# Later key norms in the node attention; eight exp buffers, paired value products and two-part projections in the causal attention

## The diff under test

In the nodes the norm of the second projection of a unit is issued at iteration 7 instead of 6, except in units with `qt == 3` that also project keys (there the second is a query projection). In section "l" the exp tiles go to eight buffers in `slots` 1, which is free in this section, instead of four in `att`. TensorE takes value products (and diagonal sums) only at even iterations, two tiles at a time, tiles `i-4` and `i-3`; the quad sum goes from `i-3` to `i-5`. A projection is issued in two parts of four products at iterations `at` and `at+1`, its norm at `at+3` (was `at+4`); VectorE evicts it one iteration earlier and takes its maximum one iteration earlier. The rows of the unit before (logarithm and reciprocal on ScalarE) come after tile 3 instead of 2, and VectorE's `finish` of a unit comes six iterations after the unit's last tile. One wait is added in `quad_part`, for the sum before that reads `tre[:, 2048:3072]`.

```diff
+    def ltile(i):
+        return sl(1, (i % 8) * 1024, 1024)
...
@@ tensor_program, attention_l
-                a = att[:, (i % 4) * 1024:(i % 4 + 1) * 1024]
+                a = ltile(i)
...
-                for at in (i, i - 1, i - 2, i - 4):
+                for at in (i - 0, i - 1, i - 3,):
...
-                    c0, c1 = {at: (0, 3), at + 1: (3, 6), at + 2: (6, 8), at + 4: (0, 0)}[i]
+                    c0, c1 = {0: (0, 4), 1: (4, 8), 3: (0, 0)}[i - at]
                     if kind == "q":
-                        if i == at + 4:
+                        if i == at + 3:
...
-            for i in range(-1, n + 3):
-                if 0 <= i - 2 < n:
-                    values(i - 2)
-                if 0 <= i - 3 < n and not is_diag(*seq[i - 3]) and seq[i - 3][1] % 4 == 3:
-                    quad_sum(i - 3)
-                if 0 <= i - 2 < n and is_diag(*seq[i - 2]):
-                    diagonal_sum(i - 2)
+            for i in range(-1, n + 6):
+                old = [k for k in (i - 4, i - 3) if 0 <= k < n and i % 2 == 0]
+                for k in old:
+                    values(k)
+                if i % 2 == 0 and 0 <= i - 5 < n and not is_diag(*seq[i - 5]) and seq[i - 5][1] % 4 == 3:
+                    quad_sum(i - 5)
+                for k in old:
+                    if is_diag(*seq[k]):
+                        diagonal_sum(k)
                 if i + 1 < n:
                     scores(i + 1)
                 if i >= 0:
@@ tensor_program, attention, beside (nodes)
-                    if kind != "F" and p == (4, 6)[n_th]:
+                    if kind != "F" and p == ((4, 6) if u[2] == 3 and makes_k(u) else (4, 7))[n_th]:
                         norm(kind, u, n_th == 1)
@@ scalar_program, attention
-                if i >= 4:
-                    u4, p4 = seq[i - 4]
+                lag = 8 if tag == "l" else 4
+                if i >= lag:
+                    u4, p4 = seq[i - lag]
...
-                a = att[:, (i % 4) * 1024:(i % 4 + 1) * 1024]
+                a = ltile(i) if tag == "l" else att[:, (i % 4) * 1024:(i % 4 + 1) * 1024]
...
-                if prev is not None and p == (2 if tag == "l" else 3):
+                if prev is not None and p == (3 if tag == "l" else 3):
                     rows(prev)
@@ vector_program, attention_l
-                    trd.tell(v.tensor_tensor(quad(g), tile(i - 1), tile(i), ALU.add), seq[i])
+                    trd.tell(v.tensor_tensor(quad(g), ltile(i - 1), ltile(i), ALU.add), seq[i])
                     return
-                trd.tell(v.tensor_tensor(tre[:, 2048:3072], tile(i - 1), tile(i), ALU.add), seq[i])
+                if g >= 1:
+                    v.wait_ge(prd.sem, prd[quads[g - 1]])
+                trd.tell(v.tensor_tensor(tre[:, 2048:3072], ltile(i - 1), ltile(i), ALU.add), seq[i])
...
+            ends = {seq.index((u, 4 * u[2] + 3)): u for u in units[:-1]}
             for i in range(n + 2):
-                if i >= 3 and i - 3 in starts:
-                    kind, h, b = starts[i - 3]
+                if i >= 2 and i - 2 in starts:
+                    kind, h, b = starts[i - 2]
...
-                if i >= 5 and i - 5 in starts:
-                    kind, h, b = starts[i - 5]
+                if i >= 4 and i - 4 in starts:
+                    kind, h, b = starts[i - 4]
...
-                if i < n and seq[i][1] == 3 and before_unit(seq[i][0]) is not None:
-                    finish(before_unit(seq[i][0]))
+                if 0 <= i - 6 < n and i - 6 in ends:
+                    finish(ends[i - 6])
```

More of the change, by code:

```diff
@@ L1301, in mask @@
                 off = (p - 4 * u[2]) * 128
-                a = tile(i)
+                a = ltile(i)
                 dch.mark(dch.n)
```

## The computation

```python
def attention(x):                        # the kernel's section "l": 16 heads of 64, T = 2048, D = 1024
    q, k, v = heads(x @ Wq + bq), heads(x @ Wk + bk), heads(x @ Wv + bv)
    att = softmax(where(causal, q @ k.T / 8, -inf))
    return layernorm((att @ v) @ Wo + bo)

def nodes(x):                            # the kernel's sections 0 to 5: 8 heads of 128
    for c in range(6):
        q = ew[c, 0] * (node[c-1] @ We[eq] + be[eq])
        k = ew[c, 1] * (node[ik] @ We[ek] + be[ek])
        v = ew[c, 2] * (node[iv] @ We[ev] + be[ev])
        o = softmax((q @ Wq[c]) (k @ Wk[c]).T / sqrt(128)) (v @ Wv[c]) @ Wo[c]
        node[c] = act_w[c] * o + q
    return layernorm(node[5])

xn = layernorm(x)
out = x + attention(xn) * silu(nodes(xn))
```

## Baseline

| what | value |
|---|---|
| median of 3 runs | 4463.46 us (4462.44 to 4464.3) |
| profiled execution: time, span | 4461.73 us, 4460.2 us |
| spans of the cores | 4453.6 to 4460.2 us |
| TensorE (matmul) busy | 4041.4 us, 91% |
| VectorE, ScalarE busy | 2626.7 us (59%), 2459.1 us (55%) |
| chain that ended last | PE 76%, DVE 15%, issue 5%, ACT 3% |
| causal attention, 128 to 606 us: PE, DVE, ACT busy | 395.79, 282.02, 335.20 us of 478 |
| its granted TensorE clock | 0.93 |
| node attention, 2870 to 3020 us: PE, DVE, ACT busy | 139.05, 111.30, 111.95 us of 150 |
| its granted TensorE clock | 1.00 |

### One profiled run, no edit

The page is one execution under the profiler, slowest core; times in us unless marked ns, Lnnn a source line. Parts: engine busy times, 40 slices in busy tenths (PEclk is TensorE's granted clock), DMA queues, the critical chain, the costliest instruction groups (busy, mean ns, idle before and its releaser), DMA issues.

```text
span 4460.2 us, 64826 instructions; the slowest of 8 cores (4453.6 to 4460.2 us)
## 1 busy us (share of the span) xinstructions
PE 4041.4 (91%) x18981; PEld 1698.0 (38%) x18981; DVE 2626.7 (59%) x4514; ACT 2459.1 (55%) x2585; POOL 153.0 (3%) x177
## 2 busy tenths in 40 slices
PE   7888899999899999999998999999999999999983
PEld 3222234334344334443343443343443334433331
DVE  4566642677723777426777237776257774267767
ACT  3676653667705767306678017675136773067763
POOL 1000000000000000000000000000000000000003
PEclk9999999999999999999999999999999999999996
DMA  6200115103143002353021351021340032300014
GB/s 138 38 1 1 20 34 86 29 14 49 25 83 50 15 20 43 84 87 44 15 52 24 95 77 31 15 49 22 70 65 14 20 81 60 54 6 8 3 34 160
DMA packets 190851, 202.46 MB, mean 45 GB/s; under 512 B 131910, under 2 KB 132086, under 8 KB 189944
## 3 DMA queue, kind: packets, MB, share of 16 engines
q0 software_dynamic: 45520, 91.24, 14.3%
q1 hardware_dynamic: 144768, 106.98, 8.9%
q10 hardware_dynamic: 232, 0.10, 0.0%
HBM read 234.98 MB, written 54.53 MB: 65 GB/s over the span
## 4 chain that ended last, share of the span: by engine, by line
PE 76%; DVE 15%; issue 5%; ACT 3%; DVEq 1%; DMA 0%; ACTq 0%; POOLq 0%; POOL 0%
PE pt L575 14%; PE pt L551 11%; PE pt L771 10%; PE pt L789 10%; PE pt L497 10%; PE pt L489 9%; PE pt L861 3%; DVE kh L1250 3%; DVE qh L1240 3%; PE pt L582 2%; ACT att L1009 2%; DVE bnc L1274 1%; DVE sqb L1252 1%; PE pt L666 1%; PE pt L643 1%
## 5 line engine op out<-in xcount | busy, mean ns | idle before, releaser
L1009 ACT ACTIVATE att<-pt,negM 128x1024 bf16<-128x1024 f32 (+1 forms) x1856 | 1990.6, 1089 | 813.7 <-PE pt L771 508.7
L771 PE MATMUL pt<-qh,kh 128*128 128x512 bf16 x3072 | 914.3, 379 | 41.9 <-ACT att L1009 37.3
L789 PE MATMUL pt<-att,slots 128*128 128x512 bf16 x3072 | 914.2, 379 | 7.4 <-issue 4.5
L1340 DVE TENSOR_TENSOR tre<-att 128x1024 bf16<-128x1024 bf16 x768 | 526.1, 685 | 63.6 <-ACT att L1009 58.6
L489 PE MATMUL pt<-slots,wx 128*128 128x512 bf16 x1792 | 497.4, 381 | 29.0 <-DVE bnc L1274 11.0
L771 PEld LDWEIGHTS pt<-qh,kh 128*128 128x128 bf16 x3072 | 291.7, 98 | 431.6 <-issue 103.4
L497 PE MATMUL pt<-slots,ksl 128*128 128x512 bf16 x1536 | 414.3, 378 | 27.6 <-DVE qh L1240 11.2
L1343 DVE TENSOR_TENSOR tre<-tre 128x1024 bf16<-128x1024 bf16 x576 | 398.9, 692 | 62.3 <-DVE tre L1340 2.7
L789 PEld LDWEIGHTS pt<-att,slots 128*128 128x128 bf16 x3072 | 296.8, 97 | 358.9 <-issue 19.8
L954 ACT ACTIVATE slots<-pt,beT 128x1024 bf16<-128x1024 f32 x56 | 62.4, 1114 | 505.7 <-PE pt L575 505.7
L575 PE MATMUL pt<-slots,wv 128*128 128x512 bf16 x1536 | 333.0, 379 | 0.0
(11 more groups left out here) (169 smaller groups left out, 3480.5 us busy)
## 6 DMA issues: line engine op xcount, KB each, us to landing
slots<-n_sp SPq DMA_DIRECT2D x40, 512.0 KB, 15.8
wv<-fWe POOLq DMA_DIRECT2D x24, 512.0 KB, 20.3
wx<-fWq POOLq DMA_DIRECT2D x24, 512.0 KB, 11.6
wu<-fWv POOLq DMA_DIRECT2D x24, 512.0 KB, 16.2
wu<-fWo POOLq DMA_DIRECT2D x24, 512.0 KB, 12.4
n_sp<-slots SPq DMA_DIRECT2D x24, 512.0 KB, 2.6
wek_sp<-fWe POOLq DMA_DIRECT2D x5, 2048.0 KB, 31.2
wv<-fWk POOLq DMA_DIRECT2D x20, 512.0 KB, 11.5
```

Source lines behind the costliest of these rows:

```text
L771: m = t.matmul(out[:, r * 512:(r + 1) * 512], kh[:, hb * T + kc * 128:hb * T + (kc + 1) * 128], qbuf(u), start=True, stop=True)
L789: m = t.matmul(pO[ui % 2], sl(Aof[tag], kc * 1024 + h * 128, 128), a[:, r * 512:(r + 1) * 512], start=(kc == 0), stop=(kc == 15))
L1009: exd.tell(s.activation(a, src, AF.Exp, bias=negM[:, nm:nm + 1], scale=0.125 if tag == "l" else 1.0), (u, p))
L1340: trd.tell(v.tensor_tensor(part if k else whole, tile(i - 1), tile(i), ALU.add), seq[i])
```

## A guess before measuring

TensorE was taken to bound both places, busy 139.05 of 150 us in a node's attention and 395.79 of 478 us in the causal one. Gains of 68 + 40 = 108 us from 4463.5 gave about 4355 us, range 4312 to 4415.

## On the chip

The kernel now needs 2.9% less time.

The changed kernel took 4336.11 and 4337.11 us, against 4463.36 us before: a ratio of 0.9709 (95% interval 0.966 to 0.9758), 127 us faster. The forecast was 4355 us, range 4312 to 4415.

The account below looks back on a forecast made before the run.

Parts of the forecast that it names:

- that the wait would go: Nodes: the key norm's wait for squared keys, 85.3 us over 126 times, goes with one iteration more; 68 us counted.
- where the rest goes: Nodes: ScalarE, busy 112 of 150 us, takes some back as longer waits of scores on exponentials, now 35.9 us.
- That moving the norm would not make VectorE late: Nodes: VectorE reads the key norm only 1.4 us after it was issued, so the delay costs it nothing.
- 40 us forecast: Causal attention: of 57 us of waits for masks and for the projections' bank, 40 us counted as gained.
- The order of the two waits: Causal attention: value products wait 33.9 us for masks, projections at least 23.1 us for maxima; both waits were to go.
- The clock: Causal part runs at a granted 0.93, nodes at 1.00; a clock change was named only as the way to lose.
- Pairs: Causal attention: paired value products make TensorE's load lumpy against two score tiles; ScalarE, 335 us busy of 478, shows.
- The adverse case: Nodes: denser work lowers the clock to 0.97, costing about 115 us, time 4470 us; chance of slower 0.03.

## Review

### Why the forecast held, and which of its terms were off

**The main cause.** Of the 127 us, about 62 come from the nodes, where the norm of the keys is issued one iteration later: that edit alone took the kernel from 4463.9 to 4402 us. About 65 come from the causal attention, and most of that from one thing: the norm of a projection goes out one iteration earlier, so that VectorE has taken its maximum from the bank before the next projection wants the bank. In a kernel with the whole change but single value products, that norm and its maximum were put back to their old place, and nothing else: it took 4395 us instead of 4340. The edit that goes with it, projections in two parts instead of three, gains nothing without it: with the norm at its old place, two parts are 12 us slower than three.

**Nodes: that the wait would go was right, its worth a little high.** TensorE had stood 85.3 us, 126 times, until VectorE had squared the keys. All of it vanished, as one more iteration of score and value products covers the squaring. The forecast counted 68 us; 62 us arrived (60 by the stretch). The step that was off is where the rest goes. It was to go to ScalarE, as longer waits of the scores on the exponentials, 35.9 us before. With the norm issued later alone those waits grew by 1 us in the list, and by 8 us in delays too short to be listed. More went to VectorE: TensorE now comes earlier to other things that VectorE has to finish. The first product of the next node's weights waits 0.31 us, 60 times (18 us), until the keys are evicted from the bank, which the standing norm had covered; the row sums come 0.21 us late 58 times (12 us). Another 3 us went to half clock. That moving the norm would not make VectorE late was right: the squares were followed by tile sums before the maximum in both kernels.

**Causal attention: 40 us forecast, about 65 measured; this is the term that was mis-sized,** in three ways.

1. The order of the two waits. The forecast gave the larger share to the value products waiting 33.9 us for VectorE's masks, and 23.1 us to the projections waiting for their bank. With value products later alone (with the eight buffers, and the later logarithm and reciprocal of the unit before) the gain was 19 us (4402 to 4383), since the wait for the bank rose from 28 to 43 us: TensorE arrived earlier at the same maximum, which stood in VectorE's queue behind the tile sums. The projections' own change, two parts and the earlier norm, gave 31 us alone (4402 to 4370), and 43 us once the mask waits were gone (4383 to 4340).
2. The clock. The forecast took the granted 0.93 of the causal part as given, and used the clock only as a way to lose. It was part of the price of the waits. In the kernel with value products later alone, TensorE stood 1.83 us for the bank; the granted clock of the 4 us after that was 0.65, and three products took 1.46 us instead of 0.82. With projections in two parts but the norm at its old place it stood 1.93 us, a stretch of 4 us behind that had 0.50, and four products took 1.89 us instead of 1.04. At 1.2 instead of 2.4 GHz twice the missing share runs at half speed: 2 x 0.07 x 482.6 = 68 us before and 2 x 0.02 x 415.8 = 17 us after, which is 51 us at half speed less, or up to 25 us of time by the rounded clocks. Not every long wait had this price: in the kernel with value products later alone, 12 of 23 waits of 1.5 us or more passed at full clock. The Trainium skill, "TensorE: Matmul & The Clock Gate", section "HAM oscillation — how this bites in real kernels", describes the same pattern for waits on DMA of about 3 to 5 us: the array idles between bursts, and the next burst runs cold. The traces here agree in kind, with VectorE in the place of the DMA, but the waits are shorter, 1.83 and 1.93 us.
3. Pairs. The forecast feared that value products in pairs would show ScalarE; they do, and bring as much as they cost. Taken apart again, one per iteration, the kernel took 4340 us instead of 4337: pairs cut TensorE's busy time in the causal stretch from 367.0 to 343.9 us at the same clock, and idle time rose from 50.6 to 72.1 us, mostly as scores waited for exponentials (19.2 to 36.6 us) and norms for squares. The Trainium skill, "TensorEngine Tiling (Array Packing)", section "Key Properties", says that a change of tiling mode drains TensorE. The traces fit that: in this attention scores use 64 rows, values 64 columns and projections the whole array, and a single 512-column norm is followed by value products 0.31 us after its start, where in the nodes, with one mode, the next product starts after 0.22. No run separated this from other differences between the two orders.

The balance of the causal stretch, on a core with full records before and after: 13 us less standing, 54 us less busy time for the same products. The pairs account for 23 of the 54, paid back as idle time. With single value products the balance is 35 us less standing and 30 us less busy time, of which the clock can account for up to 25. What the rest is was not isolated.

**The adverse case did not come.** The forecast's way to 4470 us was a clock of 0.97 in the denser nodes; it stayed at 1.00. In the causal part, denser work went with a higher clock, not a lower one.

That the total came out within 19 us of the forecast is partly luck: the nodes were 6 us too high and the causal part 25 too low.

### What to carry to other kernels

Before pricing a wait, look at the granted clock of the few microseconds around it: here many stalls of 1.5 to 2 us on the limiting engine, though not all, cost their length and a stretch at half clock, so the list of waits undervalued them. When two engines meet at a shared bank, look at where what frees it stands in the other engine's queue: here one iteration earlier was worth 55 us. Removing another wait first only brings the engine to that bank sooner; that held in both attentions. Batching products of one kind saves busy time only while the engine fed by them has work stored up; here it turned into waits for exponentials.

### What the runs showed of the hardware that was not expected

- Not every microsecond of idling costs clock: with 43 us of mask waits in 41 pieces (none over 1.5 us) the causal stretch had 0.97; with 36 us of bank waits in pieces of up to 1.9 us, and 13 us of mask waits, 0.94. Nor does every long piece: after one of 1.83 us the granted clock of the next 4 us was 0.65, after one of 1.60 us in the same trace it was 1.00. Which property of a gap decides was not isolated.
- At the half clock a burst of four 512-column products took 1.86 to 1.89 us against 1.04 us. Around two such stalls of 1.83 and 1.93 us, rows of 4 us each show a granted clock of 0.65 and 0.93 in one case, and of 0.73, 0.50 and 0.91 in the other, before it is 1.00 again.
- A delay of up to 0.3 us between products is not seen as a wait in the profile: the record of a product hides 0.16 us of it, and idle time of up to 0.15 us is not listed. Over the six nodes such delays add up to 36 us before and to 74 us with the later norm.
